# Context rounding moved ahead by a batch in a fused cross-attention block

**Profiler page.** The page is one execution under the profiler, slowest core; times in us unless marked ns, Lnnn a source line. Parts: engine busy times, 40 slices in busy tenths (PEclk is TensorE's granted clock), DMA queues, the critical chain, the costliest instruction groups (busy, mean ns, idle before and its releaser), DMA issues.

```text
span 1002.9 us, 21207 instructions
## 1 busy us (share of the span) xinstructions
PE 931.9 (93%) x7252; PEld 864.4 (86%) x7252; DVE 768.2 (77%) x1658; ACT 672.5 (67%) x2009; POOL 388.3 (39%) x498
## 2 busy tenths in 40 slices
PE   7799998899999999999997899899899897899998
PEld 6687877798989899999987798898898896799998
DVE  5576678979888988888897887886787877566674
ACT  5556556878786877777787678776677777343333
POOL 1211445534443444434333545544545555201010
PEclk9799999999999999999999899997899998899999
DMA  7311101224111111111142134212212212100100
GB/s 222 97 50 42 37 22 36 56 47 103 25 47 23 49 34 33 34 38 44 23 106 49 45 73 104 56 28 54 55 29 54 52 33 80 37 33 32 33 23 22
DMA packets 85745, 51.67 MB, mean 52 GB/s; under 512 B 43272, under 2 KB 79112, under 8 KB 85640
## 3 DMA queue, kind: packets, MB, share of 16 engines
q1 hardware_dynamic: 85640, 50.32, 19.3%
HBM read 41.64 MB, written 8.65 MB: 50 GB/s over the span
## 4 chain that ended last, share of the span: by engine, by line
PE 70%; DVE 13%; ACT 9%; issue 4%; DMA 2%; POOL 1%; SPq 1%; DVEq 0%; POOLq 0%
PE bank L1444 10%; PE bank L1445 9%; PE bank L1446 9%; PE bank L1461 5%; PE bank L1704 5%; PE bank L1684 5%; PE bank L1733 4%; PE bank L1734 4%; ACT p L809 3%; PE bank L1752 3%; PE bank L1754 3%; PE bank L1753 3%; PE bank L1713 1%; PE bank L1566 1%; PE bank L1567 1%
## 5 line engine op out<-in xcount | busy, mean ns | idle before, releaser
L613 POOL TENSOR_TENSOR oT_scaled<-oT,rsumT 128x256 f32<-128x256 f32 x128 | 98.2, 767 | 318.6 <-DVE oT L1239 177.4
L809 ACT ACTIVATE p<-bank,negmax 128x256 f32<-128x256 f32 (+1 forms) x512 | 207.6, 427 | 18.5 <-DVE negmax L1202 12.5
L1444 PE MATMUL bank<-hT_hi,w_hi 128*128 128x256 f32 x640 | 190.2, 297 | 8.5 <-DVE qkT_lo L1271 2.9
L1445 PE MATMUL bank<-hT_lo,w_hi 128*128 128x256 f32 x640 | 180.4, 282 | 0.0
L1446 PE MATMUL bank<-hT_hi,w_lo 128*128 128x256 f32 x640 | 180.3, 282 | 0.0
L1444 PEld LDWEIGHTS bank<-hT_hi,w_hi 128*128 128x128 f32 x640 | 123.3, 193 | 13.1 <-issue 10.2
L1445 PEld LDWEIGHTS bank<-hT_lo,w_hi 128*128 128x128 f32 x640 | 122.8, 192 | 0.0
L1446 PEld LDWEIGHTS bank<-hT_hi,w_lo 128*128 128x128 f32 x640 | 122.4, 191 | 0.0
L1733 PE MATMUL bank<-pT_hi,v_hi_lo 128*128 128x256 f32 (+1 forms) x384 | 102.2, 294 | 14.8 <-DVE oT L1239 4.9
L819 ACT CAST pT_hi<-bank 128x512 fp32r<-128x512 f32 x128 | 68.9, 591 | 67.6 <-PE bank L1704 67.5
L809 ACT ACTIVATION_READ_ACCUMULATOR p<-bank,negmax 128x1 f32 x512 | 110.0, 215 | 0.0
(11 more groups left out here) (204 smaller groups left out, 2788.8 us busy)
## 6 DMA issues: line engine op xcount, KB each, us to landing
rsumT<-rsums_dram SPq DMA_DIRECT2D x256, 64.0 KB, 2.8
w_stage<-in_weights SPq DMA_DIRECT2D x47, 256.0 KB, 4.5
x_in<-x_dram SPq DMA_DIRECT2D x24, 256.0 KB, 3.6
x_dram<-x_out SPq DMA_DIRECT2D x16, 256.0 KB, 3.3
l_x<-in_x SPq DMA_DIRECT2D x4, 512.0 KB, 5.2
x_dram<-l_out SPq DMA_DIRECT2D x4, 512.0 KB, 2.8
rsums_dram<-rsum SPq DMA_DIRECT2D x128, 2.0 KB, 3.2
out_dram<-x_out SPq DMA_DIRECT2D x8, 256.0 KB, 2.1
```

The source lines that it names most:

```text
L613: nc.gpsimd.tensor_tensor(on[:, :].rearrange("p (t q) -> p t q", t=NT), of[:, G % DEEP, :].rearrange("p (t q) -> p t q", t=NT), rT[:, G % ...
L809: last = nc.scalar.activation(p[:, G % 2, e, t * cols:(t + 1) * cols], scores_at(G, e, t), ACT.Exp, bias=negmax[:, G % 2, t, e:e + 1], acc ...
L1444: nc.tensor.matmul(dst, lh, rh, start=(i == 0), stop=False)
L1445: nc.tensor.matmul(dst, lh, rl, start=False, stop=False)
```

**Starting point.**

| what | value |
| --- | --- |
| time, median of 3 runs | 1008.88 us (1004.08 to 1009.33) |
| time of the profiled execution | 1004.74 us |
| its span | 1002.9 us |
| PE busy | 931.9 us, 93% |
| DVE busy | 768.2 us, 77% |
| ACT busy | 672.5 us, 67% |
| GpSimd (POOL) busy | 388.3 us, 39% |
| mean granted PE clock | 0.966 |
| stretch 522 to 660 us: PE, DVE busy, clock | 123.92 us, 111.07 us, 0.95 |
| stretch 660 to 812 us: PE, DVE busy, clock | 140.11 us, 116.27 us, 0.92 |

**Task.**

```python
h = layernorm(x, ln1_g, ln1_b)
x = attention(h, h, a1_Wq, a1_Wk, a1_Wv, a1_Wo, a1_bo) + x
h = layernorm(x, ln2_g, ln2_b)
x = attention(h, context, a2_Wq, a2_Wk, a2_Wv, a2_Wo, a2_bo) + x
h = layernorm(x, ln3_g, ln3_b)
p = h @ ff_Wp + ff_bp
u, gate = jnp.split(p, 2, axis=-1)
x = u * jax.nn.gelu(gate, approximate=False) @ ff_Wo + ff_bo + x
```

**Patch.** A second pair of tiles holds the rounded context, so that two batches' contexts can be kept. The context of batch b + 2 is transposed, rounded and split at i = 7 of batch b (that of the second batch at the last step of self-attention), into PSUM bank 3 in place of bank 7. The key projection of the current batch at i = 0 now waits until that split is done, and the projection at i = 4 waits for the layer norm's tile itself. The low part of the next batch's state (`prepare_lo`) moves from i = 3 to i = 4 on DVE. The zeros of the keys are written by GpSimd in place of DVE, in two calls of four memsets.

```diff
+            ch2 = sb("cT_hi2", [128, KT, SC], F32R, where=l1)
+            cl2 = sb("cT_lo2", [128, SC], F32R, where=l1)
...
         def c_bank(b):
-            return bank[4 if b == B else 7]
+            return bank[4 if b == B else 3]
...
+            def zero_keys(c, read):          # GpSimd
+                pool.wait_ge(y["scores"], read)
+                pool.wait_ge(y["o_lo"], read - 1)
+                for n, k_ in enumerate((kdh, kdl)):
+                    nc.gpsimd.memset(k_[0:DH, 4 * c:4 * c + 4, SC:2 * SC].bitcast(F32), 0.0).then_inc(zeros_step, 1)
+                    pool.wait_ge(zeros_step, 4 * c + 2 * n + 1)
+                    nc.gpsimd.memset(k_[DH:128, 4 * c:4 * c + 4, 0:SC].bitcast(F32), 0.0).then_inc(zeros_step, 1)
+                    pool.wait_ge(zeros_step, 4 * c + 2 * n + 2)
+                pool.sem_inc(zeros_ready, 1)
...
+                if b == B - 1 and i == 4:
+                    zero_keys(0, G)
+                if b == B and i == 0:
+                    zero_keys(1, G)
...
             # ACT, self-attention step, at its end
+                if turn and i == 7:
+                    round_context(B + 1)
             # ACT, cross-attention step
-                if i == 4 and more:
-                    round_context(b + 1)
...
+                if i == 7 and b + 2 < 2 * B:
+                    round_context(b + 2)
...
             # DVE, self-attention step
-                if turn and i == 4:
-                    zero_keys(0, G)
                 if G >= 1:
                     add_low_values(G - 1)
+                if turn and i == 7:
+                    context_low(B + 1)
             # DVE, cross-attention step
-                if i == 4 and more:
-                    context_low(b + 1)
...
-                if i == 3:
+                if i == 4:
                     prepare_lo(b + 1)
...
-                if b == B and i == 0:
-                    zero_keys(1, G)
...
+                if i == 7 and b + 2 < 2 * B:
+                    context_low(b + 2)
...
             def context(b):                  # PE
                 pe.wait_ge(y["c_in"], 32 * (b - B + 1))
+                if b > B:
+                    pe.wait_ge(y["qk_lo"], query_product(b - 1, 1))
...
             def project_keys(b, c):          # PE
-                pe.wait_ge(y["cT_lo"], b - B + 1)
+                pe.wait_ge(y["cT_lo"], b - B + (2 if c == 1 and b + 1 < 2 * B else 1))
...
             # PE, self-attention step, at its end
+                if turn and i == 7:
+                    context(B + 1)
             # PE, cross-attention step
-                if i == 3 and more:
+                if i == 4 and more:
                     pe.wait_ge(y["h_full"], KT * (b + 2))
-                    context(b + 1)
-                if i == 4 and more:
                     project_keys(b + 1, 0)
+                if i == 7 and b + 2 < 2 * B:
+                    context(b + 2)
```

More of the change, by code:

```diff
@@ L235, in build @@
             ol = sb("oT_lo", [128, PAIRS, S], F32R, where=l1)
-            sb("below_x_in", [128, 512], where=l1)
+            ch2 = sb("cT_hi2", [128, KT, SC], F32R, where=l1)
+            cl2 = sb("cT_lo2", [128, SC], F32R, where=l1)
+            sb("below_x_in", [128, 152], where=l1)
             xo = sb("x_out", [128, NT, D], where=l1)
@@ L263, in build @@
         zeros_ready = sem("zeros_ready")
+        zeros_step = sem("zeros_step")
         staged = [sem(f"weights_staged{i}") for i in range(STAGES)]
@@ L360, in c_bank, with c_hi, c_lo @@
         def c_bank(b):
-            return bank[4 if b == B else 7]
+            return bank[4 if b == B else 3]
+        def c_hi(b):
+            return (ch, ch2)[b % 2]
+        def c_lo(b):
+            return (cl, cl2)[b % 2]
         def c_src(b):
@@ L800, in round_context @@
                 act.wait_ge(y["cT"], b - B + 1)
-                nc.scalar.copy(ch[:, :, :], c_src(b)).then_inc(y["cT_hi"], 1)
+                nc.scalar.copy(c_hi(b)[:, :, :], c_src(b)).then_inc(y["cT_hi"], 1)
             def softmax_pair(G):
@@ L1193, in context_low @@
                 dve.wait_ge(y["cT_hi"], b - B + 1)
-                nc.vector.tensor_tensor(cl[:, :], c_src(b)[:, 0, :], ch[:, 0, :].bitcast(F32), ALU.subtract)
-                nc.vector.tensor_tensor(ch[RC:2 * RC, 1, :], c_src(b)[RC:2 * RC, 1, :],
-                                        ch[RC:2 * RC, 1, :].bitcast(F32), ALU.subtract).then_inc(y["cT_lo"], 1)
+                nc.vector.tensor_tensor(c_lo(b)[:, :], c_src(b)[:, 0, :], c_hi(b)[:, 0, :].bitcast(F32), ALU.subtract)
+                nc.vector.tensor_tensor(c_hi(b)[RC:2 * RC, 1, :], c_src(b)[RC:2 * RC, 1, :],
+                                        c_hi(b)[RC:2 * RC, 1, :].bitcast(F32), ALU.subtract).then_inc(y["cT_lo"], 1)
             def row_max(G):
@@ L1803, in project_values @@
                 else:
-                    last = context_product(dst, w, (ch[:, 0, :], cl[:, :], ch[:, 1, :]), False)
+                    last = context_product(dst, w, (c_hi(b)[:, 0, :], c_lo(b)[:, :], c_hi(b)[:, 1, :]), False)
                 last.then_inc(y["v"], 1)
             def project_keys(b, c):
-                pe.wait_ge(y["cT_lo"], b - B + 1)
+                pe.wait_ge(y["cT_lo"], b - B + (2 if c == 1 and b + 1 < 2 * B else 1))
                 if c == 1 or b == B:
@@ L1815, in project_keys @@
                                            [wcols(A2W + "k", kt, (4 * c + g) * 128, 128) for kt in range(KT)],
-                                           (ch[:, 0, :], cl[:, :], ch[:, 1, :]), True)
+                                           (c_hi(b)[:, 0, :], c_lo(b)[:, :], c_hi(b)[:, 1, :]), True)
                 last.then_inc(y["qk"], 1)
```

**Predicted.** PE was taken to bound the kernel, busy 93% of the span. From 1008.9 us, 10 us of wait gained (about 80% of 12.7), plus 1 us for memsets, less 1 us of new wait, was said to give about 998 us, range 990 to 1006.

**After the run.** The kernel now needs 2.8% less time.

The kernel after takes 980.76 us (median of 4 runs, 978.8 to 981.04), beside 1009.11 us before (4 runs, 1004.08 to 1013.79). The ratio is 0.9716, with a 95% interval of 0.9667 to 0.9764: about 28 us faster. The two profiled executions differ by 1002.9 - 977.0 = 25.9 us of span.

A forecast was written before the change was run, and what follows sets the result against it.

The forecast's parts named there:

- the price of the wait: Cross-attention, key projection at i = 4: PE waits 12.7 us in all for the context's low part; about 80% stays gained.
- 10 us of stay: The part of the 12.7 us of PE's wait at i = 4 expected to stay gained, about 80%.
- the same wait one instruction later: After the key projection at i = 4: PE should not meet that wait again, as DVE is about 1.2 us earlier.
- the next probabilities' low part: On DVE, behind the split and the state's low part: reached about 1.2 us earlier once both leave their place.
- The zeros: DVE's memsets at two places, removed from DVE: perhaps 1 us together as an estimate; GpSimd has room for them.
- The new place of the split: DVE at i = 7, ending just before the key projection of i = 0: 0 to 0.5 us new wait, up to 2 us in all.
- both causes: PE's wait at i = 4: the context's split (0.27 + 0.28 us) and the state's low part (0.68 us), both taken away.

**Why the prediction was wrong.**

The forecast was 998 us with a range of 990 to 1006 us; 980.76 us was measured. The direction and the place were right, the size was not: about 11 us were expected (10 us by the terms of the sum, which give 999 us) and 28 us came. The main cause of the measured gain is TensorE's clock: 16 to 17 of the 25.9 us between the two profiled executions, and it was in no term.

- **The main cause, the clock, was missing from the sum.** The step that failed is the price of the wait: 12.7 us of wait of PE at the key projection of i = 4 for the context's low part, of which 80% stay gained. It priced the wait by its own length, and put what follows it at nothing. But in the kernel before the wait also cost the clock: PE stood idle for 3.0 us until 571.0, the granted clock fell from 1.00 to 0.50 (2.4 to 1.2 GHz) and stayed there until about 578, and six of seven batches lost clock around this wait, for 3 to 10 us each. With the waits only filled by useless transposes, nothing moved, the kernel took 990.3 instead of 1010.9 us, and the seven batches took 247.5 instead of 263.7 us at a clock of 1.00: 16.2 us are the clock's, and about 1 us more, as the transposes took 11.8 us in place of 10.8 us of wait (an estimate from these two numbers). The mean clocks before say nearly the same: (1 - clock) x length is the work lost in a batch that PE bounds, and over the seven batches it sums to 17.8 us. The clock was in the table ahead of the prediction, 0.95 and 0.92 in the two stretches of cross-attention, and was not used. The Trainium skill (TensorE: Matmul & The Clock Gate, Part 1, "What's actually happening") says that throttled is the default state and activity releases it; by that rule a wait of PE can have a second price, and the trace agrees, with 0.50 behind the wait and 1.00 where it was filled.
- **The wait itself was sized about right, in part by luck.** From the filled kernel to the kernel after, the same seven batches went from 247.5 to 239.2 us, 8.3 us, where 10 us of stay had been expected; about 1 us of it is the fill's own surplus. The prediction held that PE would not meet the same wait one instruction later. In six of the seven batches that is so. In the first one, PE now waits 0.89 and 1.65 us for DVE at i = 5, where it did not wait before, in place of 3.0 us at i = 4; the clock held. And DVE reaches the next probabilities' low part only 0.7 us earlier in the batch looked at (9.31 instead of 10.03 us after the batch's mark), not 1.2 us. Ahead of the key projection the weighted values now wait 0.9 us in each batch for DVE's sums, and this is no return of the old wait: before, PE stood idle there for 0.42 us, and it now arrives 0.5 us earlier, as the context's transposes no longer stand there. This half microsecond a batch was in no term.
- **The zeros were mis-sized.** The estimate for taking them off DVE was 1 us. The four memsets are 0.46 us each and 0.6 us apart, at two places. With them back on DVE the turn to cross-attention took 52.5 us instead of 49.8 us, so they were worth about 2.7 us. This is less exact than it looks: a kernel with only the low part moved and the zeros on DVE took 51.4 us for the turn. GpSimd took them without harm, as forecast.
- **The new place of the split cost less than allowed.** Up to 2 us of new wait at the projection of i = 0 had been allowed, 1 us of it in the sum; in the batch looked at, the split ended at 585.34 and the projection began at 585.83, and no wait of PE in the seven batches is put down to the context.
- **What the two moves share.** The state's low part moved alone took 995.3 us, the context and the zeros without it 983.3 us, and all together 980.8 us. That both causes were counted into one wait was right; but they do not add up. The context's move saves nearly all of the clock without the other, and the low part's move then adds 2.5 us, a difference inside the intervals. The low part's move alone saves about half of it: three of the seven batches still lost clock, 8.5 us of work against 17.8 us before.

The account of the two profiled executions is: 16.2 us clock, 8.3 us wait, 2.7 us zeros, less 1.3 us in the rest of the program, 25.9 us. The parts are differences of stretches of three traces and add up by construction. Each is good to some 2 to 3 us: in the kernel after with only the zeros back on DVE, the same seven batches took 2.7 us more. The medians differ by a little more, 28 us. The runs of before that were not profiled had mean clocks of 0.959 to 0.964 where these are listed, and the profiled one 0.966, so the profile shows the kernel before from its better side. The wider spread of before, 1004 to 1017 us against 978.8 to 981.0 us after, would fit a clock that falls for a longer time in some runs, but this is not shown: the run of 1016.8 us had 0.960, one of 1012.3 us had 0.959.

What stays open is how the clock's fall depends on the single wait. Its length alone does not decide: a wait of 1.5 us in the kernel before was followed by a fall and one of 1.5 us with the fill was not; waits of 1.1 us (before) and 1.65 us (after) kept the clock, and one of 0.8 us with the low part moved alone was followed by a fall. Nor does moving the context a batch ahead exclude a fall: with the low part's move undone, a wait of 1.8 us for GpSimd was followed by about 3 us at half clock. The kernel after was profiled once; its other three runs had mean clocks of 0.976 to 0.983 beside the profiled 0.979.

**What to carry to other kernels.**

A wait of TensorE in a dense stretch can have two prices: its length, and what the work behind it loses at half clock. In the kernel before, seven waits of 12.7 us in all cost about 17 us of clock besides. Before costing a change that removes waits, cut the trace at one mark per iteration and look at the granted clock of each piece; where it is below 1.00 and TensorE bounds the piece, (1 - clock) x length is at stake as well, and it can be the larger term. To tell the two apart, fill the wait with useless matmuls into a free bank: if the kernel gets faster, it was the clock.

**What the runs showed of the hardware.**

- A single wait of 3.0 us on TensorE, with the engine busy for 3.55 us of the 4 us from 564 to 568, was followed by about 7 us at half clock, in which 11 matmuls were finished in 2 us instead of 19. PE's busy share is 100% there, so the busy row alone hides it.
- 98 useless transposes, about 12 us of PE work by 0.12 us each, put into waits of PE, kept the clock at 1.00 over seven batches and made the kernel 20.6 us faster (1010.9 to 990.3 us).
- Waits of the same length, 1.5 us, were followed by half clock in one trace and by none in another.
- GpSimd's memset of 64 x 480 float32 took 0.49 us, about as long as DVE's 0.46 us.
